# Two halves in one visit of TensorE, and the placement matrix moved from VectorE to ScalarE

**Profile.** How to read it: one execution, slowest core, us unless ns; L and a number is a source line. 1 busy time by engine, 2 the same in 40 slices (tenths; PEclk the granted TensorE clock), 3 DMA queues, 4 the chain that set the end, 5 groups by cost and what they waited for, 6 DMA issues and landing times.

```text
span 4995.4 us, 123845 instructions
## 1 busy us (share of the span) xinstructions
PE 4810.2 (96%) x41816; PEld 4041.5 (81%) x41817; DVE 4393.0 (88%) x5948; ACT 3319.4 (66%) x5283; POOL 3667.7 (73%) x3879
## 2 busy tenths in 40 slices
PE   6999999999999999999959999999999999999997
PEld 4788888888888888888648888888888888888885
DVE  8988888888888888888758999999899998999996
ACT  4667666666666666676536776767676676766663
POOL 7777777777777777777657777777777777777773
PEclk9999999999999999999979999999999999999998
DMA  7122212221212121212112122121212212121110
GB/s 166 46 66 47 66 46 66 46 66 46 66 46 66 46 66 46 66 46 66 32 51 55 40 55 55 40 55 40 55 40 55 55 40 55 40 55 45 50 49 17
DMA packets 193555, 269.16 MB, mean 54 GB/s; under 512 B 93505, under 2 KB 161828, under 8 KB 180097
## 3 DMA queue, kind: packets, MB, share of 16 engines
q1 hardware_dynamic: 62385, 223.42, 13.2%
q0 software_dynamic: 123584, 31.88, 7.2%
q10 hardware_dynamic: 7026, 6.21, 0.5%
HBM read 201.29 MB, written 54.94 MB: 51 GB/s over the span
## 4 chain that ended last, share of the span: by engine, by line
PE 80%; POOL 7%; issue 6%; DVE 3%; DMA 3%; DVEq 0%; POOLq 0%; ACT 0%; ACTq 0%; SPq 0%
PE ps_all L802 51%; PE ps_all L814 9%; PE ps_all L804 8%; POOL xg L607 7%; PE ps_all L837 4%; PE ps_all L789 4%; DMA xg<-in_x,idx 2%; PE ps_all L858 1%; PE ps_all L844 1%; PE ps_all L828 1%; DVE fan L1199 1%; DVE shared L1239 1%; DVE xg L1247 0%; DMA acc_all<-in_dst_rows 0%; PE ps_all L863 0%
## 5 line engine op out<-in xcount | busy, mean ns | idle before, releaser
L802 PE MATMUL ps_all<-parts,src_hot 128*128 128x448 f32 x14400 | 3443.3, 374 | 12.3 <-DVEq L1119 7.0
L802 PEld LDWEIGHTS ps_all<-parts,src_hot 128*128 128x128 f32 x14400 | 2686.4, 189 | 313.8 <-issue 78.5
L607 POOL DMA_INDIRECT xg<-in_x,idx x1979 | 1875.2, 948 | 610.2 <-issue 571.1
L607 POOL DMA_INDIRECT xg<-h_rows,idx x1883 | 1777.5, 944 | 619.7 <-issue 530.5
L676 ACT ACTIVATE src_hot<-keys,neg_key 128x384 fp32r<-128x384 int16 (+1 forms) x3072 | 1680.8, 619 | 779.8 <-PE ps_all L804 771.2
L1239 DVE TENSOR_TENSOR shared<-ps_all,at_hot 128x448 f32<-128x448 f32 x2400 | 1391.3, 618 | 240.3 <-PE ps_all L804 227.2
L1199 DVE TENSOR_TENSOR fan<-xg,ps_all 128x1280 f32<-128x1280 f32 x784 | 1159.9, 1479 | 175.3 <-DMA xg<-in_x,idx 98.8
L1247 DVE TENSOR_REDUCE xg<-shared 128x48 f32<-128x1344 f32 (+1 forms) x768 | 1237.6, 1611 | 80.9 <-DVE shared L1239 2.4
L680 ACT ACTIVATE src_hot<-src_hot 128x1536 fp32r<-128x1536 f32 (+1 forms) x768 | 1184.7, 1543 | 74.4 <-ACT src_hot L676 8.2
L804 PE MATMUL ps_all<-parts,src_hot 128*128 128x448 f32 x2400 | 877.3, 366 | 0.0
L814 PE MATMUL ps_all<-fan,h_sb 128*32 128x160 f32 x12544 | 593.4, 307 | 102.7 <-DVE fan L1199 87.8
(11 more groups left out here) (135 smaller groups left out, 1255.2 us busy)
## 6 DMA issues: line engine op xcount, KB each, us to landing
keys<-key_d SPq DMA_DIRECT2D x96, 832.0 KB
h_d<-h_sb SPq DMA_DIRECT2D x49, 1056.0 KB
h_sb<-h_d SPq DMA_DIRECT2D x49, 1056.0 KB
xg<-in_x,idx POOLq DMA_INDIRECT x1979, 2.4
xg<-h_rows,idx POOLq DMA_INDIRECT x1883, 2.4
ef<-in_ef_t SPq DMA_DIRECT2D x49, 420.0 KB
acc_all<-agg_t SPq DMA_DIRECT2D x1, 3161.0 KB
idx<-in_src_tiles SPq DMA_DIRECT2D x98, 32.0 KB
```

The lines of the kernel that those rows point to most:

```text
L607: pool.indirect_dma_start(out=xg[:, buf, at, 0:C], out_offset=None, in_=rows_of, in_offset=bass.IndirectOffsetOnAxis(ap=idx[:, buf, at:at ...
L802: pe.matmul(ps_g[j], src_hot[k % 2][:, kb, j * P:(j + 1) * P], parts[:, m * WHOLE + kb, :], start=(kb == 0 and m == 0), stop=False)
```

**Old kernel.**

| what | value |
| --- | --- |
| median of three runs | 4998.25 us (4997.73 to 5000.47) |
| profiled execution: its time, its span | 4997.25 us, 4995.4 us |
| TensorE (PE) busy | 4810.2 us, 96% |
| VectorE (DVE) busy | 4393.0 us, 88% |
| GpSimd (POOL) busy | 3667.7 us, 73% |
| ScalarE (ACT) busy | 3319.4 us, 66% |
| granted TensorE clock, mean | 0.986 of full speed |
| GpSimd's waits for the products (L814), 400 to 2200 us | 24.7 us in 81 waits, the longest 0.3 us |
| the same, 2800 to 4600 us | 62.8 us in 109 waits, the longest 3.5 us |
| GpSimd's gathers in the second round | 1883, 944 ns each |
| TensorE from one gathered tile (seven matmuls) to the next, second round | 1.42 us, 0.20 us a matmul |
| VectorE's `place` (L1253) | 98 times 1348 ns |

**Task.**

```python
w = relu(edgefeats @ fnet_w1 + fnet_b1) @ fnet_w2 + fnet_b2      # 13 -> 32 -> 256
W = w.reshape(-1, 16, 16)
inv_deg = 1.0 / maximum(segment_sum(ones, dst, n_nodes), 1.0)
for _ in range(2):
    xj = hx[src]                                                  # gather of rows
    m = einsum('ei,eio->eo', xj, W)
    agg = segment_sum(m, dst, n_nodes) * inv_deg[:, None]         # scatter-add of rows
    hx = gru_cell(agg, hx)
return layernorm(x + hx)
```

**Change tried.** The eight steps of a super-block become four visits of two halves. In one visit TensorE does both halves' products, then the short matmuls that fall due, then the six or seven gathered tiles of both halves. VectorE makes the spreads one visit ahead, in front of and between the picks, and picks both halves' rows in the visit. ScalarE follows the same order. The matrix `place` is no longer made by one comparison of VectorE but by eight ScalarE operations (the distance, per column block) and a ninth (one minus the distance, cut at zero). The scatter of the first round is done in one piece instead of two. LEAD goes from 4 to 6 halves. The branch for rare edges (`general_path`) is moved out into functions of its own and stands in the last visit; the loops of TensorE and VectorE are written with a hint on their back edges. Numbers and shapes of the gathers, products and selection matrices stay as they are. The diff, cut to its core:

```diff
@@ -31,7 +32,7 @@
 CHUNK = 12
 LN_EPS = 1e-5
 BY_PE = ((3, 3, 3, 3, 3, 3, 3, 3), (3, 3, 3, 4, 3, 3, 3, 4))
-LEAD = 4
+LEAD = 6
 DUO = 2
 DUOS = TQ // DUO
 ROW32 = 32
...
@@ -679,6 +677,20 @@
                 hot_of = src_hot[k % 2][:, :, 0:some * P]
                 act.activation(hot_of, hot_of.bitcast(F32), ACT.Relu, bias=1.0, scale=-1.0).then_inc(s_src_hot, some)
 
+            def places_far(rnd, s, sup, part):
+
+                if part == 0:
+                    act.wait_ge(s_slots, 1)
+                    wait_pos(act, s_sc, sup)
+                for b in range(part * BPS, (part + 1) * BPS):
+                    act.activation(place[:, b, :], iota[:], ACT.Abs,
+                                   bias=slot_of[:, bass.ds(s * 2 * BPS + b, 1)]).then_inc(s_place_far, 1)
+
+            def places(sup):
+
+                act.wait_ge(s_place_far, 2 * BPS * (sup + 1))
+                act.activation(place[:], place[:], ACT.Relu, bias=1.0, scale=-1.0).then_inc(s_place, 1)
+
             def keep_sides(rnd, k):
...
@@ -724,27 +736,42 @@
                 def emit(i, par, rnd=rnd):
                     sup = rnd * NSUP + 2 * i + par
                     buf, _ = ring(rnd, i, par)
-                    for k in range(HPS):
-                        if k == 0 and not is_last(i):
-                            src_hots(rnd, i + par, 1 - par, 2 * i + par + 1, 0)
-                        if k == 0 and not is_first(i, par):
+                    rows_next = (rnd, i + par, 1 - par, 2 * i + par + 1)
+                    for v in range(VISITS):
+                        first, second = 2 * v, 2 * v + 1
+                        if not is_last(i):
+                            if v == 0:
+                                src_hots(*rows_next, first)
+                            src_hots(*rows_next, second)
+                        if v == 0 and not is_first(i, par):
                             keep_agg(sup - 1)
-                        if k > 0 and k + 1 < HPS and not is_last(i):
-                            src_hots(rnd, i + par, 1 - par, 2 * i + par + 1, k + 1)
-                        keep_products(sup, k)
-                        if is_last(i) and k >= SIDE_FROM:
-                            keep_sides(rnd, k)
+                        keep_products(sup, first)
+                        keep_products(sup, second)
+                        if v == 0 and not is_first(i, par):
+                            places_far(rnd, 2 * i + par - 1, sup - 1, 0)
+                        if v == 1 and not is_first(i, par):
+                            keep_turned(sup - 1, 1 - buf)
+                            places(sup - 1)
                         if rnd == 0 and not is_last(i):
-                            if k == 0:
+                            if v == 0:
                                 wait_pos(act, s_h_out[1 - buf], 16 * (i + par))
-                            relu(sup + 1, 1 - buf, k)
-                        if k == 2 and not is_first(i, par):
-                            keep_turned(sup - 1, 1 - buf)
-                        if not is_last(i) and k == 0:
-                            src_hots(rnd, i + par, 1 - par, 2 * i + par + 1, 1)
+                            relu(sup + 1, 1 - buf, first)
+                        if not is_last(i):
+                            if v + 1 < VISITS:
+                                src_hots(*rows_next, second + 1)
+                        elif v > 0:
+                            keep_sides(rnd, first)
+                            keep_sides(rnd, second)
+                        if rnd == 0 and not is_last(i):
+                            relu(sup + 1, 1 - buf, second)
+                        if v == 0 and not is_first(i, par):
+                            places_far(rnd, 2 * i + par - 1, sup - 1, 1)
 
                 for_supers(act, emit)
                 last_buf, _ = ring(rnd, PAIRS, 0)
+                places_far(rnd, NSUP - 1, rnd * NSUP + NSUP - 1, 0)
+                places_far(rnd, NSUP - 1, rnd * NSUP + NSUP - 1, 1)
+                places(rnd * NSUP + NSUP - 1)
                 keep_agg(rnd * NSUP + NSUP - 1)
                 keep_turned(rnd * NSUP + NSUP - 1, last_buf)
 
...
@@ -845,19 +872,43 @@
                                      agg_sb[:, j].rearrange("p q w -> p (q w)"), fold[:], start=True, stop=True)
                 last.then_inc(s_turn, 1)
 
-            def scatter(rnd, sup, buf, pair, bank=4):
-
-                blocks = (2 * pair, 2 * pair + 1) if rnd == 0 else range(BPS)
-                if pair == 0:
-                    pe.wait_ge(s_agg_t, sup + 1)
-                    pe.wait_ge(s_sums, TSETS * (sup + 1))
-                    pe.wait_ge(s_place, sup + 1)
-                wait_pos(pe, s_add, sup * BPS + (2 * pair if bank == 4 else 0))
-                for j in range(2):
-                    for b in blocks:
-                        last = pe.matmul(ps_window(rnd, b, bank), agg_t[:, buf, 2 * b + j, 0:rows_of(rnd)],
-                                         place[:, 2 * b + j, :], start=(j == 0), stop=(j == 1))
+            def scatter(rnd, sup, buf):
+
+                pe.wait_ge(s_agg_t, sup + 1)
+                pe.wait_ge(s_sums, TSETS * (sup + 1))
+                pe.wait_ge(s_place, sup + 1)
+                wait_pos(pe, s_add, sup * BPS)
+                for pair in ((0, 1), (2, 3)) if rnd == 0 else (range(BPS),):
+                    for j in range(2):
+                        for b in pair:
+                            last = pe.matmul(ps_window(rnd, b), agg_t[:, buf, 2 * b + j, 0:rows_of(rnd)],
+                                             place[:, 2 * b + j, :], start=(j == 0), stop=(j == 1))
                 last.then_inc(s_sc, 1)
+
+            def general_path(rnd, i, par, s):
+
+                if is_first(i, par) and rnd == 0:
...
@@ -894,53 +945,33 @@
                         pe.wait_ge(s_relu, (sup + 1) * HPS)
                     else:
                         pe.wait_ge(s_h_in[buf], 16 * (i + 1))
-                    for k in range(HPS):
-                        products(sup, buf, k)
-                        if not is_first(i, par):
-                            if k == 0:
-                                pe.wait_ge(s_super, sup)
-                                own_sums(rnd, sup - 1, 1 - buf, 1)
-                                aggregate(sup - 1)
-                            if k == 2:
-                                pe.wait_ge(s_sums, TSETS * sup)
-                                turn(sup - 1)
-                            if k - 4 in range(visits(rnd)):
-                                scatter(rnd, sup - 1, 1 - buf, k - 4)
-                        if k == 6:
+                    for v in range(VISITS):
+                        first, second = 2 * v, 2 * v + 1
+                        products(sup, buf, first)
+                        products(sup, buf, second)
+                        if v == 0 and not is_first(i, par):
+                            pe.wait_ge(s_super, sup)
+                            own_sums(rnd, sup - 1, 1 - buf, 1)
+                            aggregate(sup - 1)
+                        if v == 1 and not is_first(i, par):
+                            pe.wait_ge(s_sums, TSETS * sup)
+                            turn(sup - 1)
+                        if v == 2 and not is_first(i, par):
+                            scatter(rnd, sup - 1, 1 - buf)
+                        if v == 3:
                             if not is_first(i, par):
                                 pe.wait_ge(s_add, sup * BPS)
                             own_sums(rnd, sup, buf, 0)
-                        if rnd == 0 and not is_last(i):
-                            hidden(rnd, i + par, 1 - par, sup + 1, k)
-                        if not is_last(i):
-                            if is_first(i, par) and k == 0:
-                                pe.wait_ge(s_parts, rnd + 1)
-                            gather_rows(rnd, s + 1, k)
-                        elif k >= SIDE_FROM:
-                            side_gates(rnd, k)
-
-                    if is_first(i, par) and rnd == 0:
...
-                                        pe.wait_ge(s_hot_x, sums_x)
-                                        pe.matmul(ps_x[0:CNT + 1, P + WC:P + WC + XWIN], msg_x[:], hot_x[:],
-                                                  start=True, stop=True).then_inc(s_sum_x, 1)
+                            general_path(rnd, i, par, s)
+                        if is_first(i, par) and v == 0:
+                            pe.wait_ge(s_parts, rnd + 1)
+                        for k in (first, second):
+                            if rnd == 0 and not is_last(i):
+                                hidden(rnd, i + par, 1 - par, sup + 1, k)
+                            if not is_last(i):
+                                gather_rows(rnd, s + 1, k)
+                            elif k >= SIDE_FROM:
+                                side_gates(rnd, k)
 
                 for_supers(pe, emit, LOOP_PAIRS)
```

(186 more changed lines are left out.)

**Predicted.** The prediction took GpSimd's gathers as the bound, with a floor near 4950 us: 4998 us minus 42 us of real waits for TensorE, plus a few us at the ends of the rounds, gave about 4960 us, range 4935 to 5015.

**After the run.** Change in run time: +3.0%.

The changed kernel takes 5149.72 us (median; 5146.8 to 5157.26) against 4998.35 us for the kernel before in the same comparison: a ratio of 1.0304, 95% interval 1.0292 to 1.0315. It is 3% slower.

What follows compares the result with a forecast made beforehand.

Steps and rivals of the forecast that it cites:

- The step that VectorE isn't the limit, and that the placement matrix leaves it: On VectorE, per block: 1.35 us of placement leave an engine that isn't the limit; ScalarE takes on some 3.5 us.
- The step that each change from gathered tiles to products costs TensorE 0.2 us, so that 0.8 us per block go: On TensorE: a seam costs about 0.2 us; four of eight per block go, 0.8 us, less in the first round.
- The step that GpSimd sets the pace, and that its real waits of 42 us are all there is to gain: GpSimd's gathers, 1.249 us each, fill 4824 of 4995 us; only about 42 us of real waits for TensorE can go.
- The wider lead: GpSimd's lead over TensorE, six halves: claimed to give GpSimd more room, with no size of its own.
- The prediction's adverse case: Late ScalarE matrices, two VectorE spreads before picks: TensorE stalls 1.5 us per block, kernel about 5040 us; slower at all: 0.17.

**Why the prediction was wrong.**

The prediction was about 4960 us, a gain of 38 us, in a range of 4935 to 5015 us, and it gave a slower kernel a chance of 0.17; the kernel took 5149.72 us, 151 us more than before.

**Main cause.** The change moved register loads, and a test that follows one of them, on VectorE from behind long instructions to behind short ones, so that VectorE, whose picks free the places that TensorE's gathered tiles need, stands still about 2.8 us per super-block. The load and test of the rare path's flag now follow two instructions of 0.28 us and leave a hole of 1.5 us on the mean (144.5 us in 98 times, of which some 30 us stay when the branch is left out), where a reduce of 1.55 us hid them before. Four window adds in a row, each with its own load, leave 1.3 us (128.7 us over 96 blocks) where two pairs left 0.3 us. With the branch left out on VectorE and TensorE the changed kernel took 5052.85 us, with the loads of the adds moved apart, each behind a long instruction, 5076.48 us, with both 5009.6 us: 140 of the 151 us. The kernel before without its branch took 4992.96 us, 0.04% under its time with it and inside the noise, so the branch costs by its place.

**The step that VectorE isn't the limit, and that the placement matrix leaves it.** This step failed, and with it the forecast. It counted VectorE's busy time, 88% before, and took off the 1.35 us of the placement matrix. The busy time did fall, by 88 us, but register loads are not counted as busy, and the idle time in front of the spreads and the adds came to more than what left (273 us, where the same two came to 44 us before). It also took the total for the place: in the last two visits of a block VectorE has no slack, and TensorE waits there for its picks (202.7 us in all, 105.7 us of them between 2800 and 4600 us, where its gathers stood idle 12.3 us in the whole run before). Left out on VectorE alone the branch gives 88 us; on TensorE alone, where it makes a hole of 1.1 us, 3 us, which is no difference beyond the spread of the runs.

**The step that each change from gathered tiles to products costs TensorE 0.2 us, so that 0.8 us per block go.** Right in size, as far as modelled times can tell: TensorE's busy time fell by 72 us over 98 blocks, 0.73 us each. It brought no time. Even with the branch left out and the loads moved apart, TensorE waits for picks 44 us between 2800 and 4600 us, 1.2 us per block, and the second-round block takes 48.48 us against 48.36 us before; what was saved is stood out again waiting for VectorE.

**The step that GpSimd sets the pace, and that its real waits of 42 us are all there is to gain.** The bound was nearly right for the kernel before: 40 gathers of 1.249 us make 50.0 us, and first-round blocks took 49.75 us, so the cost of a gather was put about 0.5% too high. But it bounds the gain only. In the changed kernel GpSimd waits 179 us for TensorE, and second-round blocks take 50.63 us against its 47.5 us. The wider lead did not help. GpSimd's wait is for the products to come within six halves of it; where TensorE and VectorE are the slower side for a whole round, it uses up any lead and then waits at their pace. That is argued from the program: the lead was not changed alone.

**The prediction's adverse case** named 5040 us by another road: ScalarE's matrices made late and two spreads ahead of the picks, a stall of 1.5 us per block. The second-round block grew by 2.3 us, and most of it came from a place that this case did not name. A part of its road is seen: TensorE waits for ScalarE's matrices 84 us in all (68.2 at the weight loads and 15.7 at the matmuls). With the loads of the adds moved apart and nothing else changed, 1.1 us of that are left; with only the branch left out there are 113 us (88.3 and 24.5). So ScalarE's lateness goes with the holes between the window adds, and not with the new order of the visit as such. By which way they reach ScalarE was not traced.

**What stays open.** With the branch left out and the loads moved apart 14 us remain (5009.6 us against 4995.38 us for the kernel before in the same comparison, 13.4 us between the profiled spans). They lie at the start (11.6 us more to block 1), in the second round's blocks (6 us) and around the turn of the rounds (5 us), less 5 us in the first round's blocks and 4 us at the end. What is waited for there was not tried. Nor was it tried what the placement on ScalarE, the wider lead, the scatter in one piece or the hints on the loops' back edges do by themselves, or what the branch costs at a better place of the changed kernel.

**What to carry to other kernels.**

When a loop is reordered, list the instructions that the busy time leaves out (register loads, tests, branches) and see what stands directly ahead of each: behind an instruction of 1.5 us or more they were free here, behind 0.3 us ones a load left a hole of about 0.55 us and a load with a test one of about 1.5 us. Load addresses one at a time behind long instructions and well before they are used, and put a branch directly behind a long instruction of its engine. A gain counted on one of several engines that run at nearly the same pace has to be followed through the order of the others, place by place, before it is put into the sum.

**What the runs showed of the hardware.**

The register load itself is short in the trace, and the hole it leaves is several times that. VectorE's sequencer for the branch, from the changed kernel (durations ns min/median/max):

```profile
L1297 DVEq FUSED_REGOPS  x182: 57/183/216, 112.0 to 5085.2; - x182
L1297 DVEq TENSOR_LOAD <-meta x98: 299/306/548, 111.4 to 5084.9; - x98
L1297 DVEq SEQ_ASSERT  x98: 23/23/35, 112.2 to 5085.4; - x98
...
L1299 DVEq COMPARE_BRANCH  x98: 56/138/161, 112.3 to 5085.5; - x98
```

The compare alone in the kernel before:

```profile
L1322 DVEq COMPARE_BRANCH  x98: 56/56/76, 106.4 to 4933.5; - x98
```

A load of 306 ns, two register operations (57 and 190 ns in the block at 3535 us), a check of 23 ns and the compare (median 138 ns) add up to about 0.7 us; the hole in that block is 1.67 us, and what fills the rest was not taken apart. The Trainium skill ("Advanced Engine Details and Errata", Control Flow Timing) puts a compare-and-branch at about 108 ns. The trace has 56 ns (median) at the old place and 138 ns at the new one. Why it took longer there is not shown; the difference is 8 us over 98 blocks, so it is a small part of the 97 us that the branch costs. And the holes don't add up: leaving out the branch gave 97 us and moving the loads of the adds apart 73 us, but both together gave 140 us.
